# First layer: attention tiles of 128 and 14 rows in place of 114 and 71, masked blocks left out, 64-row matmuls of two lanes interleaved

### What is the reference?

```python
# first attention: 8 query heads of 64 (32 plain + 32 rotary), 2 key heads, causal
c_q = _rms(x @ W_DQ, q_ln_w)                       # 128 -> 64
q_nope = (c_q @ W_UQ).reshape(B, T, H, DN).transpose(0, 2, 1, 3)
q_rope = (c_q @ W_QR).reshape(B, T, H, DR).transpose(0, 2, 1, 3)
c_kv = _rms(x @ W_DKV, kv_ln_w)                    # 128 -> 128
k_nope = (c_kv @ W_UK).reshape(B, T, KVH, DN).transpose(0, 2, 1, 3)
v = (c_kv @ W_UV).reshape(B, T, KVH, HD).transpose(0, 2, 1, 3)
k_rope = (x @ W_KR).reshape(B, T, KVH, DR).transpose(0, 2, 1, 3)
# rotary, head norms, softmax of the scores with keys > row hidden, P @ v, output projection, + x
# second attention: 8 heads of 16 on the normalised result, softmax without a mask
```

### Which lines change?

The 142 query rows and keys of each head are cut into a main tile of 128 and a tail of 14. `q`, `qsq` and `qbd` store the mains of all heads first, then the tails of all heads, so each stationary tile is one contiguous run of columns. In the first attention the main rows are multiplied with the first 128 keys only (the last 14 keys are hidden from them by the mask), and the tails of four heads form one tile of 56 rows. The two lanes that are worked on together take key heads in opposite order, and their matmuls alternate. `P` is transposed in one round for each step; `PT` is split in `PTm` (128 keys) and `PTr` (14 keys). The query projections of the two weight packs are held in rows 0 to 63 and 64 to 127 of one constant and alternate, with the latent query transposed into both halves. In the second attention the 14 keys of four heads go to four column groups of 32.

```diff
...
-CR = 114
-NCH = 5
-RW = NCH * CR
+TM = 128
+TR = T - TM
+NCH = G + 1
...
-        v = sb("v", [TH, LL, 2, KVH * HD])
-        q = sb("q", [D, LL, RW])
+        vm = sb("vm", [TM, LL, KVH * HD])
+        vr = sb("vr", [TR, LL, KVH * HD])
+        q = sb("q", [D, LL, G * T])
         q1 = sb("q1", [D, LL, 2 * T])
-        qsq = sb("qsq", [D, LL, RW])
-        rq = sb("rq", [CR, LL, NCH, KVH])
-        nb = sb("nb", [CR, LL, KVH, NCH])
-        P = sb("P", [CR, LL, NCH, T])
-        PT = sb("PT", [TH, LL, 2, 2 * RW])
+        qsq = sb("qsq", [D, LL, G * T])
+        rq = sb("rq", [TM, LL, NCH, KVH])
+        nb = sb("nb", [TM, LL, KVH, NCH])
+        P = sb("P", [TM, LL, NCH, TM + 32])
+        PTm = sb("PTm", [TM, LL, H, T])
+        PTr = sb("PTr", [128, LL, 2, T])
...
+        def head_of(l, step):
+            return step if l % 2 == 0 else 1 - step
...
+        def keep_PT_main(it, l, tag, step):
+            need(nc.scalar, it, l, f"pt_done_{tag}{step}")
+            nc.scalar.activation(heads(l, tag, step)[:, :, :TM], ps[l][:, X, :].rearrange("p (i n) -> p i n", n=TM), ACT.Copy).then_inc(s(f"PTm_{tag}{step}"), 1)
+        def keep_PT_rest(it, l, tag, step):
+            need(nc.vector, it, l, f"pt_done_{tag}{step}")
+            copy = nc.vector.tensor_copy
+            if tag == "a":
+                copy(heads(l, tag, step)[:, :, TM:], ps[l][:, Y, :G * TR].rearrange("p (i n) -> p i n", n=TR))
+                ins = copy(PTr[:TR, l, head_of(l, step), :G * TR].rearrange("p (i n) -> p i n", n=TR),
+                           ps[l][:TR, Y, 64:64 + G * TR].rearrange("p (i n) -> p i n", n=TR))
+            else:
+                ins = copy(PTr[:, l, step, :TM], ps[l][:, Y, :TM])
+                if step:
+                    copy(PTm[:, l, :, TM:], ps[l][:, Y, TM:TM + H * TR].rearrange("p (h n) -> p h n", n=TR))
+                    ins = copy(PTr[:, l, :, TM:], ps[l][:, Y, 256:256 + 2 * TR].rearrange("p (o n) -> p o n", n=TR))
+            ins.then_inc(s(f"PTr_{tag}{step}"), 1)
...
-                        v_.tensor_tensor(q[:, l, 2 * T * r:2 * T * r + 2 * T], ps[l][:, Y, :2 * T], q1[:, l], ALU.add).then_inc(s(f"q_{r}"), 1)
+                        v_.tensor_tensor(main(q, l)[:, 2 * r:2 * r + 2], qp[:, :, :TM], q1v[:, :, :TM], ALU.add)
+                        v_.tensor_tensor(tails(q, l)[:, 2 * r:2 * r + 2], qp[:, :, TM:], q1v[:, :, TM:], ALU.add).then_inc(s(f"q_{r}"), 1)
...
-            def transposes_P(it, l, tag, a, khalf):
-                for bank, c0, n in PARTS:
-                    for i in range(n):
-                        ins = tr(ps[l][:TH, bank, CR * i:CR * i + CR], P[:, l, c0 + i, TH * khalf:TH * khalf + TH], ident[:CR, :CR])
-                ins.then_inc(s(f"pt_done_{tag}{a}{khalf}"), 1)
...
+            def scores_a(lanes, step):
+                def part(l, out, rows, columns, keys, start):
+                    k = head_of(l, step)
+                    mm(ps[l][:rows, out[0], out[1]:out[1] + keys], q[HD * k:HD * k + HD, l, columns], kT[HD * k:HD * k + HD, l, :keys],
+                       start=start, stop=False, skip_group_check=True)
+                for g in range(G):
                     for l in lanes:
-                        need(pe, it, l, *(before if a == 0 else (f"PT_{tag}01",)))
+                        part(l, (X, TM * g), TM, slice(TM * g, TM * g + TM), TM, g == 0)
+                for l in lanes:
+                    part(l, (Y, 0), G * TR, slice(G * TM, G * T), T, True)
+                for l in lanes:
+                    mm(ps[l][:, X, :], identb[:], consts["maskm"][:], start=False, stop=True, skip_group_check=True)
+                    c0 = HD * head_of(l, step)
+                    mm(ps[l][:G * TR, Y, TM:T], identb[c0:c0 + G * TR, c0:c0 + G * TR], consts["maskt"][c0:c0 + G * TR], start=False, stop=True,
+                       skip_group_check=True).then_inc(s(f"s_done_a{step}"), 1)
+            def scores_b(lanes, step):
+                for l in lanes:
+                    for j in range(G):
+                        bank, at = (X, T * j) if j < 3 else (Y, 0)
+                        ins = mm(ps[l][:, bank, at:at + T], qbd[:, l, TM * (2 * j + step):TM * (2 * j + step) + TM], k2T[:, l], start=True, stop=True)
+                    if step:
+                        ins = mm(ps[l][:H * TR, Y, T:2 * T], qbd[:, l, H * TM:], k2T[:, l], start=True, stop=True)
+                    ins.then_inc(s(f"s_done_b{step}"), 1)
+            def transposes_a(l, step):
+                for g in range(G):
+                    tr(ps[l][:, X, TM * g:TM * g + TM], P[:, l, g, :TM], ident[:])
+                tail = G * TR
+                tr(ps[l][:, Y, :tail], P[:tail, l, G, :TM], ident[:tail, :tail])
+                tr(ps[l][:TR, Y, 64:64 + tail], P[:tail, l, G, TM:T], ident[:tail, :tail]).then_inc(s(f"pt_done_a{step}"), 1)
+            def transposes_b(l, step):
+                for j in range(G):
+                    tr(ps[l][:, X, TM * j:TM * j + TM], P[:, l, j, :TM], ident[:])
+                for j in range(G):
+                    ins = mm(ps[l][32 * j:32 * j + 32, Y, :TM], P[:, l, j, TM:], ident[:], start=True, stop=True)
+                if step:
+                    tail = H * TR
+                    tr(ps[l][:, Y, TM:TM + tail], P[:tail, l, G, :TM], ident[:tail, :tail])
+                    for j in range(G):
+                        ins = mm(ps[l][32 * j:32 * j + 32, Y, 256:256 + 2 * TR], P[:tail, l, G, TM:], ident[:tail, 2 * TR * j:2 * TR * j + 2 * TR],
+                                 start=True, stop=True)
+                ins.then_inc(s(f"pt_done_b{step}"), 1)
...
-                        tr(ps[l][:64, X, TH * u:TH * u + TH], cn[:, l, u, :64], ident[:TH, :TH])
+                        for half in (0, 64):
+                            mm(ps[l][half:half + 64, X, TH * u:TH * u + TH], cn[:, l, u, :64], ident[:TH, :TH], start=True, stop=True)
...
-                        for w, bank in (("wqa", X), ("wqp", Y)):
-                            for c in range(2):
-                                ins = mm(ps[l][:, bank, T * c:T * c + T], consts[w][:, 2 * r + c], cqT[:, l], start=True, stop=True)
+                        for c in range(2):
+                            for bank, rows in ((X, slice(0, 64)), (Y, slice(64, 128))):
+                                ins = mm(ps[l][:, bank, T * c:T * c + T], consts["wq2"][rows, 2 * r + c], cqT[rows, l], start=True, stop=True)
...
-                        for u in range(2):
-                            for k in range(KVH):
-                                def cut(columns):
-                                    return columns if u == 0 else columns.rearrange("p (h u n) -> p h u n", h=2, u=2)[:, :, 1]
-                                c = RW * k + 2 * T * r
-                                ins = mm(cut(ps[l][HD * k:HD * k + HD, r, :2 * T]), v[:, l, u, HD * k:HD * k + HD], cut(PT[:, l, u, c:c + 2 * T]),
-                                         start=(u == 0), stop=(u == 1), skip_group_check=True)
+                        for k in range(KVH):
+                            mm(ps[l][HD * k:HD * k + HD, r, :2 * T], vm[:, l, HD * k:HD * k + HD], PTm[:, l, G * k + 2 * r:G * k + 2 * r + 2],
+                               start=True, stop=False, skip_group_check=True)
+                        for k in range(KVH):
+                            ins = mm(ps[l][HD * k:HD * k + HD, r, :2 * T].rearrange("p (c n) -> p c n", n=T)[:, :, TM:], vr[:, l, HD * k:HD * k + HD],
+                                     PTr[:TR, l, k, 2 * TR * r:2 * TR * r + 2 * TR].rearrange("p (c n) -> p c n", n=TR),
+                                     start=False, stop=True, skip_group_check=True)
...
+                    mm(ps[l][:, Y, :D], xT[:, l, :TM], consts["wv"][:], start=True, stop=True)
+                    for j in range(4):
+                        ins = mm(ps[l][32 * j:32 * j + 32, Y, D:2 * D], xT[:, l, TM:], consts["wv"][:], start=True, stop=True)
...
+                            mm(ps[l][32 * j:32 * j + 32, Y, :T], v2m[:, l].rearrange("p h e -> p (h e)")[:, D * hh + 32 * j:D * hh + 32 * j + 32], PTm[:, l, hh],
+                               start=(odd == 0), stop=False, skip_group_check=True)
...
```

More of the change, by code:

```diff
@@ new lines, in rows_over_sums, with over @@
+        def rows_over_sums(it, l, tag, step):
+            a = head_of(l, step) if tag == "a" else step
+            need(nc.vector, it, l, f"exp_{tag}{step}")
+            nc.vector.reciprocal(rsum[:, l, a], rsum[:, l, a]).then_inc(s(f"rsum_{tag}{step}"), 1)
+            need(nc.vector, it, l, f"rsum_{tag}{step}")
+            def over(rows, c0, n, keys):
+                return nc.vector.tensor_tensor(P[:rows, l, c0:c0 + n, :keys], P[:rows, l, c0:c0 + n, :keys],
+                                               rsum[:rows, l, a, c0:c0 + n].unsqueeze(2).broadcast_to([rows, n, keys]), ALU.mult)
+            if tag == "a":
+                over(TM, 0, G, TM)
+                ins = over(G * TR, G, 1, T)
+            else:
```

(46 more changed lines are left out.)

172 lines of the change are left out of this document (87 added, 85 removed).

### What did one profiled run look like?

The page is one execution under the profiler, slowest core; times in us unless marked ns, Lnnn a source line. Parts: engine busy times, 40 slices in busy tenths (PEclk is TensorE's granted clock), DMA queues, the critical chain, the costliest instruction groups (busy, mean ns, idle before and its releaser), DMA issues. The chain is left out here.

```text
span 4982.4 us, 67326 instructions
## 1 busy us (share of the span) xinstructions
PE 3107.4 (62%) x18427; PEld 2534.8 (51%) x18427; DVE 2701.1 (54%) x8413; ACT 1845.7 (37%) x6818; POOL 2273.5 (46%) x3113
## 2 busy tenths in 40 slices
PE   5778888888888988888864194555555330222220
PEld 2367777677777777777753193444444220222210
DVE  0046565666555556655645063656565580777771
ACT  0034444444444444444432061111111010988860
POOL 0023333333332333333311404777777306999996
PEclk9867777877777677777875596656666555555555
DMA  9600000000000000000001321000010113222214
GB/s 335 151 7 8 6 7 8 8 7 5 8 8 6 6 8 8 6 6 8 7 16 47 103 63 33 22 22 22 21 22 21 55 39 92 56 59 58 63 42 114
DMA packets 238133, 197.46 MB, mean 40 GB/s; under 512 B 37789, under 2 KB 226995, under 8 KB 233290
## 3 DMA queue, kind: packets, MB, share of 16 engines
q1 hardware_dynamic: 193306, 151.93, 10.6%
q0 software_dynamic: 27296, 19.18, 1.6%
q10 hardware_dynamic: 17344, 23.63, 1.4%
HBM read 130.97 MB, written 65.68 MB: 39 GB/s over the span
## 5 line engine op out<-in xcount | busy, mean ns | idle before, releaser
L383 POOL TENSOR_SCALAR l_rstd<-l_mv 71x2 f32<-71x2 f32 x192 | 39.1, 203 | 1139.1 <-DVE l_mv L441 1134.0
L697 PE MATMUL l_ps<-l_c_ident,l_P 114*71 114x114 f32 x2560 | 427.4, 333 | 120.6 <-DVE l_P L464 99.8
L1469 POOL TENSOR_SCALAR f_pieces<-f_hn,f_slope,f_shift 128x128 f32<-128x128 f32 x612 | 471.5, 784 | 0.0
L1497 ACT ACTIVATE f_pieces<-f_hn,f_shift,f_slope 128x128 f32<-128x128 f32 x1190 | 467.7, 483 | 0.0
L697 PEld LDWEIGHTS l_ps<-l_c_ident,l_P 114*71 114x71 f32 x2560 | 365.7, 189 | 182.9 <-DVE l_P L464 126.5
L1549 PE MATMUL f_y_ps<-f_w,f_hs 128*128 128x128 f32 x272 | 69.6, 438 | 415.7 <-DVEq L1652 415.7
L470 ACT ACTIVATE l_PT<-l_ps 71x342 f32<-71x342 f32 (+1 forms) x512 | 178.4, 403 | 390.8 <-PE l_ps L697 390.1
L686 PE MATMUL l_ps<-l_kT,l_q 64*114 64x142 f32 x1280 | 303.2, 411 | 10.4 <-DVE l_PT L470 10.3
L455 DVE TENSOR_REDUCE l_nb<-l_ps 114x3 f32<-114x426 f32 (+1 forms) x512 | 239.7, 519 | 121.9 <-PE l_ps L690 110.9
L631 ACT ACTIVATE l_P<-l_ps,l_nb,l_rq 114x142 f32<-114x142 f32 x640 | 288.4, 476 | 16.0 <-DVE l_nb L544 16.0
L470 DVE COPY l_PT<-l_ps 71x342 f32<-71x342 f32 (+1 forms) x512 | 202.4, 443 | 169.6 <-PE l_ps L697 165.9
(11 more groups left out here) (266 smaller groups left out, 8461.8 us busy)
## 6 DMA issues: line engine op xcount, KB each, us to landing
pt_x<-in_x SPq DMA_DIRECT2D x24, 1568.0 KB
f_w<-in_f_w SPq DMA_DIRECT2D x136, 144.5 KB
sorted<-pt_zeros ACTq DMA_DIRECT2D x13, 1024.0 KB
l_h<-h SPq DMA_DIRECT2D x128, 71.0 KB
f_x<-sorted SPq DMA_DIRECT2D x34, 256.0 KB
y<-f_y SPq DMA_DIRECT2D x34, 256.0 KB
f_x<-sorted SPq DMA_DIRECT2D x80, 64.0 KB
y<-f_y SPq DMA_DIRECT2D x80, 64.0 KB
```

What stands on the lines that cost most here:

```text
L697: ins = tr(ps[l][:TH, bank, CR * i:CR * i + CR], P[:, l, c0 + i, TH * khalf:TH * khalf + TH], ident[:CR, :CR])
L1469: line = lambda dst, src, a, b: gp.tensor_scalar(dst, src, a, b, ALU.mult, ALU.add)
L1497: return a_(dst, src, ACT.Identity, scale=a, bias=b)
```

### How long did it take before?

| | before |
|---|---|
| median time | 4968.03 us |
| profiled execution | 4984.18 us |
| span of its core | 4982.4 us |
| TensorE matmul busy | 3107.4 us (62%) |
| TensorE weight load busy | 2534.8 us (51%) |
| VectorE busy | 2701.1 us (54%) |
| ScalarE busy | 1845.7 us (37%) |
| GpSimd busy | 2273.5 us (46%) |
| granted TensorE clock, mean | 0.676 |
| instructions | 67326 |

### Did it help?

Run time went up by 0.86%.

With the change the kernel takes 5005.0 us (median of 7 runs, 4984.26 to 5034.51), against 4970.69 us for the kernel before in as many runs. The ratio is 1.0086, 95% interval 1.0053 to 1.0119: slower by a little under 1%. The profiled execution took 5034.51 us against 4984.18. It was the slowest of its seven, so the two profiled spans lie 50 us apart where the medians lie 34 apart.

What follows compares the result with a forecast made beforehand. TensorE was taken to bound the first layer; savings summed to 175 us per 1000, about 60% (105 us) kept, making 0.12 x 2290 = 275 us over the layer: 4695 us, between 4500 and 4870.

Steps and rivals of the forecast that it cites:

- TensorE bounds the first layer.: First layer, 1000 to 1500 us: TensorE is busy 437 of 500 us, VectorE 297 and ScalarE 232.
- The halves of the array run at once.: Alternating 64-row score matmuls and query projections overlap on the array's halves: 65 and 40 us saved per 1000.
- the masks: Masks in the first layer: 10 us saved per 1000.
- The transposes.: Of 40 transposes an image (185 us), 16 full ones remain, some short and narrow ones: 50 us saved per 1000.
- The small tails.: Masked value products lose most of their second half (31 us), 20 saved per 1000; small matmuls costing full price were a risk.
- The doubled latent transposes and the divided key and value projections: Doubled query transposes and divided value projections in the first layer: 10 us more per 1000.
- The share that is kept.: About 60% of the 175 us per 1000 is kept, 105 us, as TensorE waits for VectorE and the clock may fall.
- The clock.: TensorE's granted clock was 0.59 where less busy, 0.76 in the layer, so part of the gain may go back.
- the slower case: Halves don't run at once, small matmuls cost full price, clock sinks towards 0.6: about 5100 us; slower by over 1%, chance 0.06.
- the dear tails: Part of the way to slower: the many small matmuls of 14 or 32 rows cost as much as full ones.

Runs made afterwards that it cites:

- the eight kernels: The kernel before (4970.69 us), the changed kernel (5005.0 us) and the six follow-up runs, which took between 4766.85 and 5137.4 us.
- the gap cut in two: The changed kernel, with each lane's scores in the second attention waiting for that lane's data alone: 4966.67 us, ratio 1.0014 to the kernel before.
- projections less paired: The changed kernel, with query projections issued both columns of the lower half first, then both of the upper: 4971.52 us, ratio 1.0014 to the kernel before.

### Why was the prediction wrong?

The prediction was 4695 us, 4500 to 4870, with 0.88 for faster. The kernel took 5005.0 us, 0.9% more than before.

**The main cause.** TensorE's work in a turn of the first layer did fall, by 4.5 us of 45.6 at full clock, but its waits rose by 6.8 us (about 0.9 of them an unrecorded mask matmul), and the low clock took about as much as before (16.3 us for 16.9). So the saving that was forecast, 275 us, was lost in two ways: less busy time went away than was reckoned (5.1 us a turn for 12.5), and more than all of it came back as waiting. The largest of the new waits is 2.9 us a turn for GpSimd's query tiles of the second attention. TensorE reaches them sooner, by the query projections' saving, and a joint wait for both lanes makes it stand until the second lane's are ready. With that wait taken lane by lane again, and not a matmul changed, the kernel took 4966.67 us, 1.0014 of the time before (0.9981 to 1.0048); that is 38 us less than the changed kernel. That accounts for nearly all of the 0.9%. It isn't the only edit that does: with the joint wait left in and the matmuls of the query projections in another order the kernel took 4971.52 us, mostly because the low clock took 14.3 us a turn for 16.3. The wait doesn't explain why the change gains nothing: the other 3 us of new waits, for P, for the copies of its transpose and ahead of the projection, are read from the trace and were not taken out one by one. That they cost time is likely, not shown.

**"TensorE bounds the first layer."** This step failed. TensorE is busy 437 of 500 us before the change, but busy time at the low clock is stretched time. With the scaling of P left out of the kernel before, which removes VectorE's work and no matmul, the kernel took 4766.85 us for 4958.01, 4.0% less. TensorE's waits hardly changed in it (8.8 to 8.4 us a turn); the same matmuls took 6.3 us a turn less, since more of them got the full clock. So the busy 62.5 us are no floor that only fewer matmuls can lower: 45.6 us of them are work at full clock and the rest is stretch. It is not off the path either: from the kernel with its waits taken lane by lane (4966.67 us), undoing the alternation of the first attention's scores alone led to 5137.4 us.

**The halves of the array run at once.** This step was right. The scores of the first attention with their masks fell from 11.7 to 6.3 us of matmul a turn (5.4 less, or 4.5 with the unrecorded mask matmuls; forecast 4.6 and 0.7 for the masks), and the query projections from 6.2 to 3.3 (2.9; forecast 2.9). The price behind it was misread, though: 236 ns for a matmul with 64 rows against 140 with 128 is the clock and not the rows. In the kernel before, both kinds start 121 ns apart at the high level and 238 at the low one, and those with 64 rows mostly ran at the low one. At full clock the scores gave back 3.1 us of the 5.4 and the projections 1.8 of the 2.9. The page "TensorE: Matmul & The Clock Gate" of the Trainium skill, section "The mechanism", says that matmuls on different row groups of the array overlap. The trace agrees: at the low clock, matmuls of the two halves start 33 ns apart in the scores and 7 ns apart in the projections, and one half's next one follows 213 and 239 ns after its last.

**The transposes.** Forecast 3.6 us less a turn, measured 3.2 (13.0 to 9.8). Right in size, but their stages took only 1.4 us less, since TensorE waits 5.8 us in them for P and its copies where it waited 4.0.

**The small tails.** Mis-sized. The value products were to save 1.4 us a turn and cost 1.7 more (first attention 4.5 to 5.3, second 2.1 to 3.0). In the second, 16 records of mains and 16 of 32-row tails take 0.69 us each at full clock: a tail streams the same 142 columns. In the first attention the lower clock is the larger part: at full clock those products went only from 3.0 to 3.1 us. The doubled latent transposes and the divided key and value projections were to cost 0.7 us a turn and cost 2.0, 1.3 of it at full clock.

**What was put at nothing.** With these terms 7.8 us of the 12.5 are left, and only 5.1 came. The rest is in stages that the forecast took as unchanged: the scores of the second attention (5.2 to 6.5 us of matmul a turn) and the key transposes with the sums of squares (2.4 to 4.0). At full clock the first has less work than before (5.1 to 4.6) and the second the same (2.4), so what they lost they lost to the low level, behind the new wait for GpSimd.

**The share that is kept.** The step that decided. 12.5 us a turn were forecast as saved (175 us per 1000 with 14 turns in them) and 40% of it given to waits and clock, by judgement. Only 5.1 us of busy time went away, and waits took 6.8. There is a slip in the sum as well: 105 us kept of 1000 is 0.105 of 2290 us, 240 us and not the 275 of the forecast, which would have made it about 4730 us. That doesn't change the outcome.

**The clock.** It was named as a risk and as the slower case's reason: a fall from 0.76 towards 0.6. It stayed at 0.75. Of the three things that were named for the slower case, only the dear tails came about, and it was the waits that made the kernel slower. What was missed is that it is not a drag that follows TensorE's load, but a term of its own that edits without a matmul move by several microseconds a turn.

### What carries over to other kernels?

Before pricing a saving on a busy engine, ask what the next thing is that it will wait for, and how long that has been ready: here TensorE came to the query tiles 2.5 us after lane 0's were ready, but only 0.4 us after both lanes' (medians of 31 turns), and a saving of 2.9 us with a joint wait for both used up far more than that. A busy share doesn't prove a bound when part of the busy time runs at half clock; take work off another engine in one experiment, and see whether the kernel gets shorter. Where lanes are put together for one stage's sake, keep the waits of the other stages per lane (38 us here).

### What did the runs show of the hardware?

- The low clock costs more than the matmuls that were saved (4.5 us a turn). Over the eight kernels the low level (1.2 GHz) added between 9.9 and 20.0 us to a turn whose matmul work lay between 41.1 and 46.3 us. With VectorE's scaling left out of the kernel before, the mean clock rose from 0.75 to 0.84 and TensorE's busy time fell by 10% with the same 12065 records. Within one kernel the time goes with it too: of 25 executions of the kernel before, the two fastest (4931.68 and 4932.03 us) had a mean granted clock of 0.689 and the two slowest (5003.07 and 5000.95 us) 0.677.
- Distances follow the level. The distance from start to start of the 142-column score matmuls with 128 rows is 121 ns at the high level and 238 ns at the low one, in both kernels. It doesn't depend on whether the stationary tile has 114 or 128 columns.
- For matmuls with 2 moving columns it does: 100 ns apart with 114 stationary columns and 112 ns with 128, both at the high level. So what sets the distance is not the moving columns. The page "TensorE: Matmul & The Clock Gate" of the Trainium skill, section "Step-by-step: what each phase is for", says that loading time scales with the stationary columns; 112/100 against 128/114 agrees; but two records with 56 stationary columns start 73 ns apart, so it isn't in proportion all the way down.
- After the gap ahead of the second attention's first scores (2.9 us on the mean, 3.8 at most) 79% of their time lay at the low level, and at mid-stage they were low in every turn. With the gap cut in two 6% did, and before the change, with hardly a gap, 6% as well. With a gap of 2.4 us on the mean (projections less paired) it was 48%. The page "TensorE: Matmul & The Clock Gate" of the Trainium skill, section "What's actually happening", ties the low level to an idle array and the high one to a busy one. That agrees here, but by it alone the changed kernel with its longer waits should have stood lower on the whole, and the mean stayed at 0.75. What places the low stretches in a turn stays open.
